# Gated-attention and expert kernel: wide work moved off GpSimd, constants derived from the identity, four copies of the split weights, new orders

**Profile.** One profiled execution on the slowest core, in us unless ns is written; L12 is line 12 of the kernel. 1 busy time (PEld: TensorE's weight loads), 2 busy tenths in 40 slices (PEclk: granted clock), 3 DMA queues, 4 the chain that ended last, 5 costly groups with the idle time before them and its releaser, 6 DMA issues.

```text
span 172.3 us, 2613 instructions
## 1 busy us (share of the span) xinstructions
PE 136.7 (79%) x749; PEld 95.4 (55%) x749; DVE 141.7 (82%) x421; ACT 92.7 (54%) x182; POOL 85.9 (50%) x147
## 2 busy tenths in 40 slices
PE   6889597805871279989793998997999999999950
PEld 6745243203250243975582586764877868779840
DVE  1798998999988968897897979989999998982432
ACT  2069597998498739883966536536141111440140
POOL 1699935012706560168667775492455441852242
PEclk9999789975599656999999699999999999999997
DMA  5690000000000000000000000000000000022004
GB/s 154 186 270 18 2 0 0 4 0 0 2 0 0 0 2 0 0 6 0 0 0 0 0 4 0 0 2 2 4 0 0 0 6 0 0 61 65 0 3 119
DMA packets 7295, 3.91 MB, mean 23 GB/s; under 512 B 481, under 2 KB 7154, under 8 KB 7282
## 3 DMA queue, kind: packets, MB, share of 16 engines
q1 hardware_dynamic: 7282, 3.75, 7.5%
HBM read 2.70 MB, written 1.05 MB: 22 GB/s over the span
## 4 chain that ended last, share of the span: by engine, by line
PE 33%; DVE 32%; issue 10%; POOL 10%; ACT 8%; SPq 3%; DMA 1%; POOLq 1%; DVEq 0%; ACTq 0%
PE ps L647 13%; PE ps L640 4%; PE ps L585 4%; PE ps L598 4%; POOL rstd L428 3%; DVE mu L926 3%; DVE y_two L919 3%; DVE kv L923 2%; DVE xn_tok L848 2%; DVE x_tok L949 2%; PE ps L522 2%; DVE turned L881 2%; POOL gw L472 1%; POOL gw L476 1%; ACT y_two L750 1%
## 5 line engine op out<-in xcount | busy, mean ns | idle before, releaser
L428 POOL TENSOR_TENSOR rstd<-veps,power 128x4 f32<-128x4 f32 x24 | 25.2, 1049 | 1.6
L585 PE MATMUL ps<-g_two,w 128*128 128x512 f32 x32 | 18.5, 704 | 1.9 <-ACT g_two L764 1.0
L674 ACT ACTIVATE squares<-ps 128x512 f32<-128x512 f32 x12 | 7.2, 597 | 16.0 <-PE ps L647 12.4
L565 PE MATMUL ps<-gst,groups 128*128 128x6 f32 x8 | 1.8, 302 | 14.3 <-DVE gst L926 14.3
L585 PEld LDWEIGHTS ps<-g_two,w 128*128 128x128 f32 x32 | 6.6, 230 | 8.2 <-issue 6.4
L819 DVE TENSOR_REDUCE square_sum<-squares 128x4 f32<-128x512 f32 x12 | 8.2, 681 | 3.4 <-ACT squares L674 3.2
L565 PEld LDWEIGHTS ps<-gst,groups 128*128 128x128 f32 x8 | 1.6, 250 | 16.2 <-issue 16.2
L640 PE MATMUL ps<-wT,pick 24*128 24x512 bf16 x32 | 10.5, 381 | 0.0
L803 DVE BATCH_NORM_STATS2 bn<-x_tok 128x6 f32<-128x128 f32 x32 | 6.9, 279 | 4.2 <-DMA x_tok<-in_L_attn_x_dram 4.1
L679 ACT ACT_TABLE_LOAD x8 | 10.3, 1283 | 0.1
L905 DVE TENSOR_TENSOR_SCAN g_two<-mu,g_two 128x512 f32<-128x512 f32 x8 | 9.7, 1217 | 0.1
(11 more groups left out here) (193 smaller groups left out, 437.0 us busy)
## 6 DMA issues: line engine op xcount, KB each, us to landing
x_tok<-in_L_attn_x_dram SPq DMA_DIRECT2D x4, 256.0 KB, 3.4
out_dram<-y_two SPq DMA_DIRECT2D x3, 256.0 KB, 2.3
w<-in_L_attn_W_dram SPq DMA_DIRECT2D x2, 256.0 KB, 2.9
we<-_ffn_expert_weights_dram SPq DMA_DIRECT2D x1, 512.0 KB, 4.9
out_dram<-y_two SPq DMA_DIRECT2D x2, 128.0 KB, 1.8
wa<-in_L_attn_Wa_dram SPq DMA_DIRECT2D x1, 128.0 KB, 3.1
wk<-in_L_attn_Wk_dram SPq DMA_DIRECT2D x1, 64.0 KB, 2.7
wv<-in_L_attn_Wv_dram SPq DMA_DIRECT2D x1, 64.0 KB, 3.0
```

The costliest lines, as they stand in the source:

```text
L428: pool.tensor_tensor(rstd[:, n, tl(c)], veps[:, n, tl(c)], power[:, :], ALU.pow).then_inc(rs_ok[n], 1)
L585: pe.matmul(bank(step, c), w1[:, P * f:P * (f + 1)], x1T[:, c, :], start=True, stop=True).then_inc(h_ps, 1)
L674: act.activation(squares[:, c, :], source, ACT.Square, scale=D ** -0.5).then_inc(sq_ok[n], 1)
```

**Timings so far.**

| | before |
|---|---|
| median of 3 runs | 174.63 us (172.85 to 174.83) |
| profiled execution: its time, its span | 174.04 us, 172.3 us |
| TensorE matmul busy | 136.7 us (79%) |
| VectorE busy | 141.7 us (82%) |
| ScalarE busy | 92.7 us (54%) |
| GpSimd busy | 85.9 us (50%) |
| granted TensorE clock, mean | 0.913 |

**Computes.**

```python
def attn(x):                                    # x: layernormed input, (8, 256, 128)
    q, k, v, g = x @ Wq, x @ Wk, x @ Wv, x @ Wg
    a_c = split_complex(x @ Wa)                 # sigmoid(|a|) * exp(i * angle(a))
    y = q * scan(a_c, k * v)                    # h_t = a_t * h_(t-1) + k_t * v_t, complex, along the sequence
    y = groupnorm_complex(y) * silu(g)          # 32 groups of 4 features, statistics over a whole sequence
    x = layernorm(x + (y @ Wo).real)
    return layernorm(x + gelu(x @ W1 + b1) @ W2 + b2) # scale and bias per feature

def experts(t):                                 # top 2 of 8 by softmax of the logits
    w = renormalised_top2(softmax(t @ router_w.T + router_b))
    return sum(w[:, e] * (t @ expert_w[e]) for e in range(8))

x = x + layernorm(attn(layernorm(x)))
x = x + layernorm(experts(layernorm(x)))
```

**Modification.** GpSimd loses all steps on 512 columns. VectorE takes "y", "whole", "mul2", "add2", "center" and all of the last sum; ScalarE takes "turns", "base" and the copy of the group means, and sums the squares of the last norm while it makes them ("sqacc5" in place of "squares5" and VectorE's "sums5"). The small arithmetic on the group variance goes from VectorE to GpSimd. The constants are no longer filled and selected on GpSimd but made from the identity by VectorE and ScalarE. The split weights are laid out in four copies over 128 partitions, but each spreading product reads only the first 32 rows; four products are issued as one step and hold four banks. All four orders are new, and TensorE's 30 warming transposes move from its first place to behind the first group means.

```diff
 TENSOR = """
-warm/0@0 turn0/0@1 cols/0@2 im_a/0@3 turn0/1@4 re_a/0@5 re_a/1@6 im_a/1@7 k/0@0 fold/0@1 v/0@2 v/1@4 k/1@1
...
+turn0/0@0 cols/0@1 im_a/0@2 turn0/1@3 re_a/0@4 re_a/1@5 im_a/1@6 k/0@7 v/0@0 k/1@1 v/1@3 turn0/2@7 fold/0@0
+turn0/3@1 q/0@3 g/0@0 g/1@2 im_a/2@6 k/2@4 re_a/2@7 k/3@0 re_a/3@5 im_a/3@1 g/2@4 q/1@2 g/3@3 means/0@4 warm/0@4
+means/1@2 attn/0@0 q/2@4 v/2@2 we0/0@6 we1/0@1 v/3@7 attn/1@3 turn1/0@0 hidden0/0@2 hidden1/0@5 hidden2/0@7
...
+mlp0/3 spread1/0@2364 mlp1/3 expert1/0 mlp2/3 expert2/0 mlp3/3 turnw/1@5 expert3/0 turn4/2@7 spread0/1@2365
+expert4/0 logits/2@7 expert0/1@4 spread1/1@2360 expert1/1 expert5/0 expert2/1 expert6/0 expert3/1 expert7/0
+expert4/1 turnw/2@5 turn4/3@7 expert5/1 spread0/2@2360 logits/3@5 expert0/2@7 expert6/1 expert1/2 spread1/2@2360
+expert2/2 expert7/1 expert3/2 turnw/3@5 expert4/2 spread0/3@2360 expert5/2 expert0/3@5 expert6/2 expert1/3
+spread1/3@2360 expert2/3 expert7/2 expert3/3 expert4/3 expert5/3 expert6/3 expert7/3
...
 GPSIMD = """
-scale0/0 scale0/1 constants/0 scale0/2 scale0/3 selectors/0 center/0 turns/0 turns/1 whole/0 whole/1 y/0
-factors/0 turns/2 scale1/0 turns/3 whole/2 y/1 factors/1 whole/3 scale1/1 y/2 factors/2 scale2/0 mul2/0 add2/0
-scale1/2 scale3/0 y/3 factors/3 scale2/1 scale4/0 mul2/1 add2/1 split/0 scale1/3 scale3/1 scale2/2 scale4/1
-mul2/2 add2/2 split/1 scale3/2 scale4/2 scale2/3 mul2/3 add2/3 split/2 scale3/3 scale4/3 scale5/0 split/3 base/3
-out/0 scale5/1 out/1 scale5/2 out/2 scale5/3
+scale0/0 scale0/1 scale0/2 scale0/3 factors/0 factors/1 scale1/0 scale1/1 factors/2 scale2/0 scale1/2 scale3/0
+factors/3 scale4/0 scale2/1 split/0 scale1/3 scale3/1 scale2/2 scale4/1 scale3/2 split/1 scale2/3 scale4/2
+scale3/3 split/2 scale4/3 split/3 scale5/0 scale5/1 scale5/2 scale5/3
 """
...
     # GpSimd
-                elif step == "y":
-                    pool.wait_ge(pr_ok, SEQ * (c + 1))
-                    pool.tensor_tensor(y_re[:, c, :], y_re[:, c, :], y_part[:, c, :], ALU.add).then_inc(y_ok, 1)
...
                 elif step == "split":
...
+                    for n in range(PARTS):
+                        four = rest.unsqueeze(2).to_broadcast([P, TC, ROWS, E])
+                        ins = pool.tensor_copy(wsp[:, c, :, :, n, :], four)
...
     # TensorE
                 elif step.startswith("spread"):
...
-                    pe.matmul(bank(step, c), pick[:, e, :], wT[:, c, :], start=True, stop=True).then_inc(wb_ps, 1)
+                    for i in range(ROWS):
+                        pe.matmul(ps[:, bank_of[step, c][i], :], pick[0:K4, ROWS * int(step[-1]) + i, :],
+                                  wT[0:K4, c, :], start=True, stop=True).then_inc(wb_ps, 1)
...
     # ScalarE
+                elif step == "turns":
+
+                    act.wait_ge(ang_ok, c + 1)
+                    act.activation(ang[:, c, :], ang[:, c, :], ACT.Copy, scale=1.0 / math.pi).then_inc(turn_ok, 1)
...
+                elif step == "sqacc5":
+                    act.wait_ge(e_ps, c + 1)
+                    for k in range(TC):
+                        t = TC * c + k
+                        ins = act.activation(squares[:, c, tok(k)], bank("expert0", c)[:, tok(k)], ACT.Square,
+                                             scale=D ** -0.5, accum_out=square_sum[:, 5, t:t + 1])
+                    ins.then_inc(ss_ok[5], 1)
...
     # VectorE
+                elif step == "whole":
+
+                    dve.wait_ge(sum_ok, c + 1)
+                    dve.tensor_scalar(ang[:, c, :], phase[:, c, :], 1.0, ROUND, ALU.mult, ALU.add).then_inc(whole_ok, 1)
...
+                elif step == "y":
+                    dve.wait_ge(pr_ok, SEQ * (c + 1))
+                    dve.tensor_tensor(y_re[:, c, :], y_re[:, c, :], y_part[:, c, :], ALU.add).then_inc(y_ok, 1)
...
+                elif step in ("mul2", "add2"):
+
+                    ready, done, by, op = ((n2_ok, u2_ok, s2_bc, ALU.mult) if step == "mul2" else
+                                           (u2_ok, a2_ok, b2_bc, ALU.add))
+                    dve.wait_ge(s_bc, 16 * 3)
+                    dve.wait_ge(ready, c + 1)
+                    dve.tensor_tensor(a2_tok[:, tl(c), :], a2_tok[:, tl(c), :],
+                                      by[:, :].unsqueeze(1).to_broadcast([P, TC, D]), op).then_inc(done, 1)
```

More of the change, by code:

```diff
@@ new lines @@
+turn0/3@1 q/0@3 g/0@0 g/1@2 im_a/2@6 k/2@4 re_a/2@7 k/3@0 re_a/3@5 im_a/3@1 g/2@4 q/1@2 g/3@3 means/0@4 warm/0@4
+means/1@2 attn/0@0 q/2@4 v/2@2 we0/0@6 we1/0@1 v/3@7 attn/1@3 turn1/0@0 hidden0/0@2 hidden1/0@5 hidden2/0@7
+mlpx/0@0 hidden3/0@2 mlp0/0 q/3@4 mlp1/0 means/2@5 mlp2/0 turn1/1@7 mlp3/0 hidden0/1@2 mlpx/1@3 hidden1/1@5
+hidden2/1@7 attn/2@2 hidden3/1@4 mlp0/1 mlp1/1 mlp2/1 means/3@0 turn1/2@5 mlp3/1 turn4/0@7 hidden0/2@2
+hidden1/2@4 logits/0@0 hidden2/2@5 mlpx/2@7 attn/3@6 mlp0/2 hidden3/2@2 mlp1/2 turnw/0@0 mlp2/2 spread0/0@3452
@@ L50 @@
[L50 to L54, removed]
@@ L55 @@
-normed5/1 squares5/2 normed5/2 squares5/3
+xnT/0 cols/0 im_sq/0 xnT/1 re_sq/0 re_abs/0 re_sq/1 lnm/0 im_sq/1 re_abs/1 k/0 lnm/1 mag/0 mag/1 k/1 log/0 log/1
+inverse/0 inverse/1 angle/0 decay/0 turns/0 angle/1 decay/1 turns/1 xnT/2 gate/0 frac_abs/0 cosine/0 sine/0
+xnT/3 frac_abs/1 k/2 re_sq/2 im_sq/2 cosine/1 re_sq/3 gate/1 sine/1 norm0/0 re_abs/2 norm1/0 gate/2 im_sq/3
+lnm/2 re_abs/3 means/0 mag/2 lnm/3 mag/3 log/2 inverse/2 log/3 inverse/3 k/3 norm0/1 norm1/1 y_normed/0 decay/2
+means/1 decay/3 angle/2 turns/2 angle/3 squares1/0 turns/3 gate/3 y_normed/1 normed1/0 frac_abs/2 cosine/2
@@ new lines @@
+sine/2 frac_abs/3 x1T/0 squares1/1 cosine/3 sine/3 gelu0/0 gelu1/0 norm0/2 norm1/2 gelu2/0 gelu3/0 normed1/1
+means/2 x1T/1 squares2/0 y_normed/2 gelu0/1 normed2/0 gelu1/1 squares1/2 norm0/3 gelu2/1 norm1/3 normed1/2
+gelu3/1 means/3 x1T/2 x2T/0 squares2/1 y_normed/3 gelu0/2 tanh/0 normed2/1 gelu1/2 squares1/3 gelu2/2 gelu3/2
+wT/0 normed1/3 squares2/2 x1T/3 base/0 x2T/1 normed2/2 gelu0/3 tanh/1 gelu1/3 gelu2/3 base/1 gelu3/3 squares2/3
+wT/1 x2T/2 normed2/3 base/2 tanh/2 base/3 wT/2 x2T/3 tanh/3 sqacc5/0 wT/3 sqacc5/1 sqacc5/2 sqacc5/3
@@ L56 @@
 """
 VECTOR = """
[L58 to L67, removed]
@@ L73 @@
[L73 to L76, removed]
+stats0/0 moments0/0 stats0/1 moments0/1 normed0/0 stats0/2 moments0/2 normed0/1 l1b2/0 stats0/3 moments0/3
+normed0/2 mag2/0 normed0/3 mag2/1 wsum/0 kv/0 den/0 den/1 kv/1 center/0 sign_inv/0 fold/0 tangent/0 sign_inv/1
@@ new lines @@
+tangent/1 sign_mu/0 sum/0 restart/0 whole/0 sum/1 frac/0 whole/1 sign_mu/1 frac/1 restart/1 kv_cos/0 kv_sin/0
+scan_re/0 scan_im/0 q_re/0 q_im/0 mag2/2 im_sums/0 kv_cos/1 y_parts/0 kv_sin/1 mag2/3 y/0 scan_im/1 den/2
+scan_re/1 den/3 q_re/1 q_im/1 sign_inv/2 im_sums/1 y_parts/1 gated/0 sign_inv/3 tangent/2 tangent/3 sign_mu/2
+y/1 sum/2 sums1/0 whole/2 sum/3 frac/2 whole/3 gated/1 kv/2 frac/3 sign_mu/3 restart/2 kv/3 kv_sin/2 kv_cos/2
+restart/3 scan_im/2 scan_re/2 q_im/2 q_re/2 sums1/1 y_parts/2 im_sums/2 y/2 kv_cos/3 kv_sin/3 scan_re/3
@@ new lines @@
+scan_im/3 sums2/0 q_im/3 gated/2 q_re/3 y_parts/3 mul2/0 add2/0 sums1/2 stats3/0 moments3/0 im_sums/3 y/3 x2/0
+stats4/0 moments4/0 we0/0 sums2/1 gated/3 logits/0 route0/0 route1/0 route2/0 route3/0 route4/0 route5/0
+route6/0 route7/0 mul2/1 route8/0 add2/1 sums1/3 stats3/1 moments3/1 we1/0 route9/0 route10/0 weigh0/0 x2/1
+sums2/2 stats4/1 moments4/1 weigh1/0 weigh2/0 weigh3/0 logits/1 route0/1 route1/1 mul2/2 add2/2 stats3/2
+route2/1 route3/1 route4/1 moments3/2 route5/1 route6/1 route7/1 route8/1 weigh4/0 weigh5/0 x2/2 stats4/2
@@ new lines @@
+weigh6/0 moments4/2 sums2/3 route11/0 route9/1 weigh7/0 weigh0/1 weigh1/1 weigh2/1 weigh3/1 mul2/3 logits/2
+add2/3 route0/2 route1/2 stats3/3 route2/2 moments3/3 route3/2 route4/2 weigh4/1 route5/2 route6/2 route12/0
+route7/2 route8/2 x2/3 weigh5/1 weigh6/1 weigh7/1 stats4/3 route10/1 moments4/3 weigh0/2 weigh1/2 weigh2/2
+weigh3/2 logits/3 route13/0 route0/3 route1/3 route2/3 route3/3 route4/3 route5/3 route6/3 route7/3 route8/3
+weigh4/2 weigh5/2 weigh6/2 weigh7/2 route14/0 route11/1 route12/1 route13/1 route14/1 route15/0 route15/1
@@ L92, in steps_of @@
         step, _, chunk = word.partition("/")
-        found.append((step, int(chunk), int(bank) if bank else None))
+        found.append((step, int(chunk), tuple(int(b) for b in bank)))
     return found
@@ L110, in sandwich @@
     PARTS = 3
+    ROWS = 4
+    K4 = P // ROWS
     NORMS = 6
@@ L119, in sandwich @@
     pe_steps, act_steps, dve_steps, pool_steps = [steps_of(t) for t in (TENSOR, SCALAR, VECTOR, GPSIMD)]
-    bank_of = {(step, c): b for step, c, b in pe_steps if b is not None}
+    bank_of = {(step, c): b for step, c, b in pe_steps if b}
     ctx = ExitStack()
@@ L180, in sandwich @@
         groups = sb("groups", [P, P])
-        pick = sb("pick", [PARTS * E, E, P], BF16)
+        pick = sb("pick", [P, E, P], BF16)
+        every = sb("every", [P, E])
+        in_group = sb("in_group", [P, D // GROUP])
         restart = sb("restart", [P, SEQ, S])
```

(171 more changed lines are left out.)

60 lines of the change are left out of this document (18 added, 42 removed).

**Effect.** Faster: a run takes 10.4% less time than it did.

The kernel after took 156.19 us (median of 4 runs, 155.81 to 156.49) beside 174.73 us for the kernel before (172.85 to 174.93): a ratio of 0.896, 95% interval 0.889 to 0.903.

What follows compares the result with a forecast made beforehand. VectorE, with ScalarE close behind, was taken to bound the kernel up to about 100 us, then TensorE until near 166 us. The terms summed to 174.6 less about 7, forecasting 167.5 us, range 160.5 to 174.5.

Steps and rivals of the forecast that it cites:

- VectorE's relief: Stretches gone, less sixteen more 512-column passes (11 us) and centring, plus less group-variance work: net 5 to 6 us off VectorE.
- the warming: 30 transposes moved behind the first group means: higher TensorE clock there gains some 2 us, start without them costs 1 to 2.
- the four banks: Spreading products of the routing weights on TensorE: holding four banks at a time costs about 1 us more.
- VectorE is slowed by GpSimd's wide steps: Stretches of VectorE beside wide GpSimd tiles, over the whole timeline: estimated cost 15 us, mostly removed by the change.
- a mean of 735 ns: VectorE's group of eight sums over 256 columns: its mean was taken to say that half of them suffer.
- the kernel ends earlier by what VectorE is relieved of: VectorE bounds the first 100 us or so; most of its 5 to 6 us comes there, so chunks reach TensorE earlier.
- GpSimd's shorter hops: GpSimd's hops on the chain between engines shorten, by about a microsecond a chunk at first.
- The way to a slower kernel: Expert stage: TensorE waits for four free banks before each spreading step, VectorE with 12 us more work lags; end about 177 us.

**Why the direction was right and the size was not.**

The main cause of the 18.5 us is the new orders, not the move of the wide steps by itself. With the new code but the orders of before the kernel took 169.75 us, 3.4 less than the 173.13 us of the kernel before measured beside it; the new orders took it on to 156.19 us, 13.6 us more. With the new orders but five wide steps of each chunk back on GpSimd it took 164.17 us, still 9.0 less than that kernel. The prediction priced VectorE's relief and put the orders, but for the warming and the four banks, at nothing.

- **VectorE is slowed by GpSimd's wide steps, about 15 us over the trace: right.** A sum on 256 columns took 1.48 us beside GpSimd's addition of y and 0.42 us alone; after, the group's mean is 422 ns. By groups some 15 us went, and VectorE's busy time fell by 7.6 us (141.7 to 134.1) with the moved work included, where 5 to 6 were forecast. One reading was off: a mean of 735 ns does not say that half of the eight sums suffer; on the timeline of before two took 1.48 us, one 0.82, and five 0.42. The product with q, which has one input in PSUM, took 0.69 us even in the middle of a wide step of GpSimd; timelines of VectorE and GpSimd in the kernel before:

```profile
84.98 0.69 DVE L911 TENSOR_TENSOR g_two<-ps,g_two 128x512 f32<-128x512 f32 x1
...
83.92 2.02 POOL L448 TENSOR_TENSOR a_tok<-a_tok,s_bc 128x512 f32<-128x512 f32 x1 [1.32 <-ACT a_tok L669]
```

The Trainium skill, SBUF — State Buffer, section "Who interferes with whom", says that a VectorE instruction with two SBUF inputs contends with a GpSimd instruction that reads SBUF. The traces agree: the sum has two SBUF inputs, the product with q one.
- **So the kernel ends earlier by what VectorE is relieved of: this step failed, both ways.** Under the old orders the freed time became a wait. Between the first and the last group means VectorE had 1.9 us less work than before and the stretch was 1.1 us longer, with 7.1 us of standing at the gating of y, where it waits for ScalarE's normed y (2.2 us before). Under the new orders the same relief was worth more than the 5 to 6 us forecast: five wide steps put back on GpSimd cost 8.0 us (164.17 us); VectorE's stretch was back, and it waited 4.9 us for one of these steps on GpSimd. What GpSimd's shorter hops gave, a term of the forecast, was not measured apart.
- **The new orders: not priced at all, the largest miss.** The sum has no term for the order in which the chunks' steps are taken. Two parts of the orders were measured by undoing them alone. First, taking chunk 1 with chunk 0: the group norm of a chunk is a chain over four engines, and the new order gives VectorE the other chunk's sums meanwhile. With chunk 1's sums, norms and means behind chunk 0's gating and attention product the kernel took 160.38 us, 4.2 more. Second, the grouped spreading products, below: 4.9 us. Together they are 9.1 us of the whole time, and 12.5 us of the two stretches in which they lie (5.3 and 7.2). The orders also carry the move of the warming, which costs 2.8 us, so that some 4 to 7 us of them (13.6 + 2.8, less 12.5 or 9.1, if the parts add) were not tried one by one; ScalarE's table loads, two fewer at 1.28 us each, are among them.
- **Four spreading products on four banks at a time cost about 1 us: wrong in sign.** A spreading product lays one expert's routing weights over all partitions, in bfloat16 among TensorE's float32 products. With one float32 step between each two of the four the kernel took 161.06 us, 4.9 more. A lone one takes 0.32 us and makes the next eight expert products 1.09 us long instead of 0.89; four together take 0.96 us and do so once. No wait for four free banks shows: TensorE's one wait in the 53.2 us of the expert stage is 0.3 us for GpSimd's split weights. The prediction has no term for TensorE's own work in this stage, in which it is nearly always busy; that work fell by 5.0 us (58.2 to 53.2 us busy for 408 instructions in both). With the new code but the orders of before it was 57.4 us, so that 4.2 of the 5.0 came with the orders.
- **The warming products in the middle gain 2 us and their absence at the start costs 1 to 2: half wrong.** These 30 transposes only keep TensorE busy. Put first again, they made the kernel 2.8 us faster, 153.41 us. The start cost was 1.8 to 3.3 us to the first means. From 60 to 70 us, where the granted clock had been 0.63 in the kernel before, it was 1.00 in either place: TensorE had been busy 10.00 of the ten us before that in the kernel after and 9.04 with the warming first, against 3.09 in the kernel before.
- **The way to a slower kernel, TensorE waiting for banks and VectorE falling behind in the expert stage: did not come.** VectorE's busy time in that stage is 48.5 us after and 48.9 us before: 0.68 us passes came, but stretches on the small routing work and the last sums of squares went.

**What to carry to other kernels.**

Where the queues of four engines are ordered by hand, relief of the busiest engine is only worth what the order lets the next wait take up; price a change of order by the longest chain that an engine stands in front of, and look what other chunk's work can be put there. On TensorE count the changes between kinds of product, not the products alone. And before work is spent on a low granted clock, look whether TensorE ends that stage: here ten us at 0.50 cost nothing.
